# Moving the router of a mixture-of-experts layer one chunk ahead of the shared expert

## What was changed

The logits of chunk c + 1, the transposes around them and the choice of its tokens move into the down tiles of chunk c. The transposes of the layer norm of chunk c + 1 move between the groups 2 to 5 of chunk c, for which its high and low parts get a second buffer, in memory that holds weights before they are split. The statistics, the rstd on GpSimd and the normalization move to group 0. The rounds of ranking are spread by a table, RANKED, over groups and down tiles; the last chunk has no round left after its groups. The transpose and the arithmetic that give the slots move ahead of the last down tile. No arithmetic is added or removed.

```diff
+    RANKED = {(0, 5): 2, (1, 0): 3, (1, 1): 3}
+    RANKED.update({(c, g): n for c in (2, 3) for g, n in ((0, 1), (1, 2))})
+    RANKED.update({(c, g): 2 if c < 3 else 4 for c in (1, 2, 3) for g in range(2, GS)})
+    RANKED.update({(0, GS + j): 2 for j in range(TPC)})
+    RANKED.update({(c, GS + j): n for c in (1, 2) for j, n in enumerate((2, 1, 1, 1))})
 ...
 @block.gpsimd          # after the low parts of sh_gate, sh_up and sh_down
             for c in range(NCH):
                 for g, r in enumerate(rows):
+                    if g == 0 and c + 1 < NCH:
+                        ln.gpsimd_rstd(pool, c + 1)
                     ...tensor_tensor(hidden_lo[0:r, g, :], ...)
-                    if g == 2 and c + 1 < NCH:
-                        ln.gpsimd_rstd(pool, c + 1)
 ...
 @block.tensor
+            logits_of(0)
             for c in range(NCH):
-                logits_of(c)
                 for g in range(GS):
                     need(pe, hidden_ready, n - 1)
                     ...gate and up products
+                        if c == 0 and g == 3 and name == "sh_gate":
+                            turn_keys(c)
-                    if g == 0:
+                    if c == 0 and g == 0:
                         turn_logits(c)
-                    if g == 3:
+                    if c >= 1 and g == 1:
                         turn_keys(c)
+                    if g >= TURN_AT and c + 1 < NCH:      # TURN_AT = 2
+                        ...
+                        ln.tensor_turn(pe, c + 1, g - TURN_AT)
                 for j in range(TPC):
-                    if c + 1 < NCH:
-                        ln.tensor_turn(pe, c + 1, j)
                     ...down product
+                    if j == 0 and c + 1 < NCH:
+                        logits_of(c + 1)
+                    if j == 1 and c + 1 < NCH:
+                        turn_logits(c + 1)
+                    if j == 2 and c + 1 == NCH:
+                        pe.wait_ge(rank_step, 2 * ROUNDS * NCH)
+                        pe.transpose(m.bank[EB][:, 0:E], kept[:, :], ...)
-            pe.wait_ge(rank_step, 2 * ROUNDS * NCH)
-            pe.wait_ge(y_added, NT - 1)
-            pe.transpose(m.bank[EB][:, 0:E], kept[:, :], ...)
 ...
 @block.vector
+            softmax_shift(0)
             for c in range(NCH):
-                softmax_shift(c)
                 for g in range(GS):
-                    if g == 2:
+                    if c == 0 and g == 2:
                         choose(c)
-                    if g == 3 and c + 1 < NCH:
+                    if g == 0 and c + 1 < NCH:
                         ln.vector_stats(dve, c + 1)
-                    if g == 4 and c + 1 < NCH:
-                        dve.wait_ge(xn_stored, 16 * (c + 2))
-                        ln.vector_normalize(dve, c + 1)
                     dve.tensor_tensor(hidden[n % 2][0:r, :], silu..., ...)
-                    if c >= 1 and g < 4:
-                        rank(c - 1, 8 + 2 * g, 10 + 2 * g)
-                    if g == 4:
-                        rank(c, 0, 2 if c + 1 < NCH else 3)
-                    if g == 5 and c + 1 == NCH:
-                        rank(c, 3, 7)
+                    if g == 0 and c + 1 < NCH:
+                        dve.wait_ge(xn_stored, 16 * (c + 2))
+                        ln.vector_normalize(dve, c + 1)
+                    if g > TURN_AT and c + 1 < NCH:
+                        ...
+                        ln.vector_lo(dve, c + 1, g - TURN_AT - 1)
+                    rank_some(c, g)
+                if c + 1 < NCH:
+                    ln.vector_lo(dve, c + 1, GS - TURN_AT - 1)
                 for j in range(TPC):
-                    if c + 1 < NCH:
-                        ln.vector_lo(dve, c + 1, j)
-                        rank(c, 2 + (3 * j + 1) // 2, 2 + (3 * j + 4) // 2)
-                    else:
-                        rank(c, 7 + 9 * j // 4, 7 + 9 * (j + 1) // 4)
                     add_y(TPC * c + j)
+                    if j == 1 and c + 1 < NCH:
+                        softmax_shift(c + 1)
+                    if j == 2 and c + 1 < NCH:
+                        choose(c + 1)
+                    rank_some(c, GS + j)
+                    if j == 2 and c + 1 == NCH:
+                        turn_slots()
```

More of the change, by code:

```diff
@@ L1418, in router_phase @@
     ln = LayerNorm(nc, m, arena, "ln4", buffers=1, first=1)
+    ln.buffers = 2
+    ln.lo.append(Arena(nc, m.stage_at).put("ln4_xt_lo1", [P, KT, CH], F32R))
+    ln.hi.append(Arena(nc, m.stage_at + 4 * GS * D).put("ln4_xt_hi1", [P, KT, CH], F32R))
     hidden = [arena.put(f"sh_hidden{i}", [P, CH], F32) for i in range(2)]
@@ L1440, in router_phase @@
     GATEB, UPB, DOWNB = (2, 3), (4, 5), (6, 7)
-    EB, TB = DOWNB
+    EB, TB = ln.banks
+    KEYB = [TB] + [EB] * (NCH - 1)
+    TURN_AT = 2
     SENTINEL = 2.0
     ROUNDS = CAP // 8
+    RANKED = {(0, 5): 2, (1, 0): 3, (1, 1): 3}
[3 more added lines that the diff above has]
+    RANKED.update({(c, GS + j): n for c in (1, 2) for j, n in enumerate((2, 1, 1, 1))})
+    assert sum(RANKED.values()) == NCH * ROUNDS
     s = nc.alloc_semaphore
@@ L1489, in _, with store_xn, store_scores @@
             sp.dma_start(a["out"][T:T + P, :], zero[:, 0:D]).then_inc(out_stored, 16)
-            for c in range(NCH):
[L1491 to L1496, removed]
+            def store_xn(c):
+                ln.wait_xn(sp, c)
+                sp.dma_start(xn_rows[:, TPC * c:TPC * (c + 1), :], ln.xn[:, :, :]).then_inc(xn_stored, 16)
+            def store_scores(c):
+                sp.wait_ge(scores_ready, c + 1)
+                sp.dma_start(score_rows[:, TPC * c:TPC * (c + 1), :], scores[:, :, 0:E]).then_inc(scores_stored, 16)
+            store_xn(0)
+            store_scores(0)
+            for c in range(NCH):
+                if c + 1 < NCH:
+                    store_xn(c + 1)
+                else:
                     sp.wait_ge(up_done, GS * NCH)
@@ L1503, in _ @@
                     sp.dma_start(out_rows[:, t, :], m.x[:, t, :]).then_inc(out_stored, 16)
+                if c + 1 < NCH:
+                    store_scores(c + 1)
             sp.wait_ge(xn_stored, 16 * (NCH + 1))
@@ L1538, in logits_of @@
                 ln.wait_lo(pe, c)
-                need(pe, y_added, TPC * c - 1)
                 product3(pe, m.bank[EB][0:E, :],
-                         [(gw_hi[:, k, :], gw_lo[:, k, :], ln.hi[0][:, k, :], ln.lo[0][:, k, :])
+                         [(gw_hi[:, k, :], gw_lo[:, k, :], ln.hi[c % 2][:, k, :], ln.lo[c % 2][:, k, :])
                           for k in range(KT)]).then_inc(logits_done, 1)
@@ L1545, in turn_logits @@
                 pe.wait_ge(logits_copied, c + 1)
-                need(pe, y_added, TPC * c)
                 for j in range(TPC):
@@ L1553, in turn_keys @@
                 for j in range(TPC):
-                    last = pe.transpose(m.bank[EB][0:E, j * P:(j + 1) * P], keys[:, j, :], m.ident[:, :])
+                    last = pe.transpose(m.bank[KEYB[c]][0:E, j * P:(j + 1) * P], keys[:, j, :], m.ident[:, :])
                 last.then_inc(keys_turned, 1)
             pe.wait_ge(w_ready["gate_w"], 1)
+            logits_of(0)
             for c in range(NCH):
-                logits_of(c)
-                hi, lo = ln.hi[0], ln.lo[0]
+                hi, lo = ln.hi[c % 2], ln.lo[c % 2]
                 for g in range(GS):
@@ L1572, in _ @@
                                   for k in range(KT)]).then_inc(done, 1)
-                    if g == 0:
+                        if c == 0 and g == 3 and name == "sh_gate":
+                            turn_keys(c)
+                    if c == 0 and g == 0:
                         turn_logits(c)
-                    if g == 3:
+                    if c >= 1 and g == 1:
                         turn_keys(c)
+                    if g >= TURN_AT and c + 1 < NCH:
+                        if g == TURN_AT + 1:
+                            pe.wait_ge(shifted, c + 1)
+                        if g == TURN_AT + (0 if c else 1):
+                            pe.wait_ge(keys_copied, c + 1)
+                        ln.tensor_turn(pe, c + 1, g - TURN_AT)
                 if c == 0:
@@ L1579, in _ @@
                 for j in range(TPC):
-                    if c + 1 < NCH:
-                        ln.tensor_turn(pe, c + 1, j)
                     t = TPC * c + j
                     if j == 0:
-                        pe.wait_ge(keys_copied, c + 1)
                         pe.wait_ge(hidden_lo_ready, GS * (c + 1) - 1)
@@ L1593, in _ @@
                     product3(pe, m.bank[DOWNB[t % 2]][:, :], terms[-1:], start=False).then_inc(y_done, 1)
-            pe.wait_ge(rank_step, 2 * ROUNDS * NCH)
-            pe.wait_ge(y_added, NT - 1)
-            pe.transpose(m.bank[EB][:, 0:E], kept[:, :], m.ident[0:E, 0:E]).then_inc(kept_turned, 1)
+                    if j == 0 and c + 1 < NCH:
[4 more added lines that the diff above has]
+                        pe.wait_ge(rank_step, 2 * ROUNDS * NCH)
```

(85 more changed lines are left out.)

## The computation

```python
def _L1_ffn_ref(hidden_states, gate_w, w_gate, w_up, w_down, sh_gate, sh_up, sh_down):
    H, F, E, TOP_K, CAP = 512, 352, 64, 6, 128           # shared width: 2 * F = 704
    x = hidden_states.reshape(-1, H)                     # layer norm of the residual
    scores = jax.nn.softmax(x @ gate_w.T, axis=-1)
    topk_w, topk_idx = jax.lax.top_k(scores, TOP_K)
    eid = topk_idx.reshape(-1)
    order = jnp.argsort(eid)                             # tokens of an expert, in order
    pos = ...                                            # place of a token in its expert
    valid = pos < CAP
    ...                                                  # the 64 experts on their tokens
    y = jnp.einsum('tkh,tk->th', out_exp.reshape(T, TOP_K, H), topk_w)
    gs = jax.nn.silu(hidden_states @ sh_gate.T)
    us = hidden_states @ sh_up.T
    return y + gs * us @ sh_down.T
x = x + _L1_ffn_ref(_layernorm(x, axis=-1), ...)
```

## Baseline

| | |
|---|---|
| median of three runs | 1881.22 us (1876.69 to 1886.66) |
| the profiled execution | 1878.89 us, span 1877.0 us |
| PE, DVE, ACT, POOL busy over the span | 90%, 58%, 37%, 33% |
| chain that ended last | DMA out_x<-e_y,row_out 22%, in the experts phase |
| PE busy in 1147.50:1206.70 (a chunk of the router phase) | 57.79 of 59.20 us, granted clock 1.00 |
| DVE busy in the same stretch | 45.30 us |
| PE busy in 1265.90:1322.00 (last chunk, without its logits) | 53.04 of 56.10 us, granted clock 0.97 |
| first gather of the experts phase | 1330.78 us |

### One profiled run, no edit

One profiled execution on the slowest core, in us unless ns is written; L12 is line 12 of the kernel. 1 busy time (PEld: TensorE's weight loads), 2 busy tenths in 40 slices (PEclk: granted clock), 3 DMA queues, 4 the chain that ended last, 5 costly groups with the idle time before them and its releaser, 6 DMA issues. The chain is left out here.

```text
span 1877.0 us, 22599 instructions
## 1 busy us (share of the span) xinstructions
PE 1693.2 (90%) x7201; PEld 1184.8 (63%) x7201; DVE 1097.0 (58%) x2379; ACT 697.1 (37%) x1316; POOL 623.2 (33%) x862
## 2 busy tenths in 40 slices
PE   6997999999997998898958999999799999999995
PEld 5885555555456666676746767676576666666663
DVE  5444766766635767666768567788544444444442
ACT  3120555555532453444432242212133333333332
POOL 3001433333640334333354141111223444334432
PEclk9997899999998999998978999999899999999998
DMA  7236356665423200000030021112699999999994
GB/s 249 105 123 184 100 150 170 177 167 156 110 61 131 116 1 1 1 1 1 1 110 1 0 69 48 46 40 105 213 338 339 330 316 342 329 333 333 338 331 105
DMA packets 120661, 284.80 MB, mean 152 GB/s; under 512 B 23457, under 2 KB 35233, under 8 KB 120289
## 3 DMA queue, kind: packets, MB, share of 16 engines
q1 hardware_dynamic: 106208, 247.71, 38.7%
q0 software_dynamic: 14336, 35.66, 9.0%
HBM read 224.03 MB, written 54.69 MB: 148 GB/s over the span
## 5 line engine op out<-in xcount | busy, mean ns | idle before, releaser
L1826 POOL DMA_INDIRECT out_x<-e_y,row_out x64 | 144.1, 2252 | 310.8 <-DVE row_out L1908 176.2
L830 ACT ACTIVATE probs<-bank 128x512 f32<-128x512 f32 (+3 forms) x384 | 167.8, 501 | 191.0 <-PE bank L778 189.3
L1096 PE MATMUL bank<-ln_xt_hi,gu_codes 128*128 128x512 f32 x352 | 151.3, 430 | 36.6 <-ACT gate_sum L1111 15.0
L753 PE MATMUL bank<-k_stack,q_stack 96*128 96x512 f32 (+3 forms) x384 | 148.4, 408 | 26.5 <-DMA k_stack<-qk_parts 14.6
L1861 PE MATMUL bank<-w_gate,xgt 128*128 128x352 f32 x512 | 163.6, 463 | 0.0
L1861 PE MATMUL bank<-w_up,xgt 128*128 128x352 f32 x512 | 161.9, 459 | 0.0
L873 DVE CUSTOM_DVE_ANT_0 masked_scores<-bank,wide_mask 128x128 bf16<-128x128 f32 (+3 forms) x256 | 116.3, 483 | 56.8 <-PE bank L753 55.9
L702 POOL TENSOR_SCALAR_AFFINE_SELECT probs<-probs 128x128 f32<-128x128 f32 x256 | 79.1, 325 | 201.2 <-ACT probs L830 197.3
L1908 DVE COPY row_out<-slot_rows 128x1 uint32<-128x1 uint32 x64 | 9.8, 152 | 228.5 <-DMA out_x<-e_y,row_out 228.5
L1097 PE MATMUL bank<-ln_xt_lo,gu_codes 128*128 128x512 f32 x352 | 143.2, 407 | 0.0
L778 PE MATMUL bank<-q_stack,k_stack 98*128 98x512 f32 (+3 forms) x384 | 141.5, 383 | 1.9 <-ACT probs L830 1.8
(11 more groups left out here) (242 smaller groups left out, 3817.5 us busy)
## 6 DMA issues: line engine op xcount, KB each, us to landing
w_gate<-in_w_gate SPq DMA_DIRECT2D x64, 704.0 KB, 6.7
w_up<-in_w_up SPq DMA_DIRECT2D x64, 704.0 KB, 8.4
w_down<-in_w_down SPq DMA_DIRECT2D x64, 512.0 KB, 9.0
q_stack<-qk_parts SPq DMA_DIRECT2D x96, 128.0 KB, 4.0
k_stack<-qk_parts SPq DMA_DIRECT2D x96, 128.0 KB, 4.1
w_down<-in_w_down SPq DMA_DIRECT2D x64, 192.0 KB, 9.7
qk_parts<-qk_stage_hi SPq DMA_DIRECT2D x32, 256.0 KB, 2.0
qk_parts<-qk_stage_lo SPq DMA_DIRECT2D x32, 256.0 KB, 2.3
```

Source lines behind the costliest of these rows:

```text
L753: pe.matmul(m.bank[MAXB[at % 3]][:, 0:cols], qs[slot][j][0:ROWS, q * P:(q + 1) * P], ks[slot][j][0:ROWS, half * CH:half * CH + cols], star ...
L830: act.activation(probs[u % PROBS][:, 0:cols], m.bank[EXPB[u % 3]][:, 0:cols], ACT.Exp, scale=scale).then_inc(exp_ready, 1)
L1096: pe.matmul(bank[:, :], gu[:, k, w], hi[:, k, :], start=True, stop=False)
L1826: pool.indirect_dma_start(out=a["out"][:, :], out_offset=bass.IndirectOffsetOnAxis(ap=row_out[e % YS][:, :], axis=0), in_=y[e % YS][:, :], ...
```

## Expected

TensorE was taken to bound the router phase: 30 us of new cost less 9.5 won makes 20.5, taken as 18 on 1881.2 because waits partly cancel. Predicted 1899 us, 1886 to 1909; slower by over 0.5% at 0.81.

## Measured

Change in run time: +0.89%.

The changed kernel takes 1898.56 us (median of five runs, 1891.24 to 1900.94) against 1878.27 us for the kernel before (five runs, 1872.79 to 1886.66): a ratio of 1.0089, 95% interval 1.0059 to 1.0118. By the ratio it is slower by about 17 us; the two medians lie 20.3 us apart.

A forecast was written before the change was run, and what follows sets the result against it.

The forecast's parts named there:

- TensorE bounds the phase, so the change can win only its idle time: Router phase: TensorE is busy 57.8 of 59.2 us of a chunk, so at most 9.5 us can be won.
- Chunk 0: the normalization waits for rstd, and rstd for sh_down_lo: Chunk 0, ahead of group 3: TensorE waits 9.5 us for the second hidden product, about 2 more for a lower clock.
- Chunk 1: rounds, statistics, rstd and normalization ahead of the second hidden product: Chunk 1: about 5 us of waiting, 2 for the clock, and 2 for logits behind the last low part.
- the wait for the logits behind the last low part: Chunk 1: logits wait behind the last low part, put at 2 us within that chunk's 9 us.
- Last chunk: four rounds a group (7.1 us) outlast a group of 5.7 us: Last chunk: the last down terms wait about 5.5 us, 2 more for the clock; 7.5 us in the sum.
- Small waits ahead of the logits of chunks 0 and 2: Chunks 0 and 2: small waits before logits cost 2 us.
- a cut of 2.5 for waits that cancel: Whole router phase: waits that follow one another partly cancel, so 20.5 us of net cost was taken as 18.
- The strongest way to the other side: Router phase: GpSimd's rstd and the rounds hide behind products, only idle time goes, and the kernel takes about 1873 us.

## Afterwards

### Why the prediction was right, and where its terms were off

The kernel became slower by 0.9%, about 17 us (the medians lie 20.3 apart), because TensorE, which sets the length of the router phase, got about 27 us of new waits and slow clock there and lost only about 10 us of old ones. The largest part, 12.0 us, comes from GpSimd's splitting of the shared expert's down weights (sh_down_lo, 7.0 us) in the first chunk. After the change TensorE needs VectorE's normalized rows there while GpSimd is still at that work, and GpSimd computes the rstd that VectorE waits for only behind it. From the start of the router phase to the logits of chunk 1 the changed kernel took 58.8 us, 55.2 with rstd computed first, and 48.4 with sh_down_lo moved to VectorE as well. The last had its rounds of ranking spread otherwise too; with that spreading and only rstd first it was 55.1.

- **TensorE bounds the phase, so the change can win only its idle time (put at 9.5 us at most).** Right. The waits of before, 3.06 us for a residual tile, 1.16 us twice ahead of the down tiles and the small ones, are gone with the 1.7 us of slow clock, and the end of the phase is 2.2 us shorter. In sum about 10.3 us came back, a little more than the bound, by small waits that it left out.
- **Chunk 0: the normalization waits for rstd, and rstd for sh_down_lo: 11.5 us.** Right in size, and the order of work it names is what stops VectorE in the changed kernel: TensorE waited 8.96 and 0.85 us and lost about 2.2 us at 1.2 GHz. The working was looser than its result. It had the wait end with the second hidden product, near 1115.5 us, where its own terms (1110.4, 3.5 and 2) make 1115.9 ahead of that product; the trace has TensorE wait first for the transposes of the normalized rows, which the change put ahead of group 3, and only the last 0.85 us for the product. The step that fell short is the reason, GpSimd's program order alone: that is only the outer layer. With rstd computed first, only 3.5 us came back; the four TENSOR_SCALARs of the normalization then took 8.3 us, one of them 5.0 and not 0.5, until the first tile of sh_down_lo had ended. They had started 0.9 us behind it, as the buffer they write was still being stored. With the normalization put ahead too, the 0.43 us instruction that makes the scores took 4.84 us, and TensorE waited 6.30 us for the keys. Only when sh_down_lo ran on VectorE (3.4 us) were the waits between the groups of that chunk gone. That kernel, in which the rounds of ranking were also spread otherwise, took 0.9958 of the time before (0.9932 to 0.9984) and 241.1 us from the start of the router phase to the first gather; with the same spreading, and sh_down_lo on GpSimd behind rstd, it took 0.9987 (0.9961 to 1.0012) and 248.0 us. The section Who interferes with whom of SBUF — State Buffer in the Trainium skill says that VectorE and GpSimd share a pair of ports to SBUF, the memory on the chip from which both work; that a VectorE instruction in a two-port mode, which tensor_scalar can have, contends with GpSimd for it, and one with two inputs in SBUF contends with what GpSimd reads; and that whoever issues first has the pair for its whole instruction while the other is blocked. The traces fit this: normalization and keys are TENSOR_SCALARs, the scores a TENSOR_TENSOR with both inputs in SBUF, and each was held up to the end of a tile of 5.6 to 5.7 us. Which mode a TENSOR_SCALAR ran in no trace here shows. Beside the same tiles MATCH_REPLACE8, MAX8 and a product with one input in PSUM kept their times.
- **Chunk 1: rounds, statistics, rstd and normalization ahead of the second hidden product: 9 us.** The place and the cause were right: TensorE waited 4.34 us there and lost 2.2 us of clock. Moving two rounds of ranking to an idle stretch of chunk 0 cut that wait to 0.81 us and the chunk from 64.5 to 59.4 us. The step that failed in size is the wait for the logits behind the last low part, put at 2 us: it was 0.6 us. The chunk cost 7.1 us.
- **Last chunk: four rounds a group (7.1 us) outlast a group of 5.7 us: 7.5 us.** Right: waits of 1.13 and 3.78 us and 2.2 us of clock, 7.1 us. With three rounds a group and two in each of the first two down tiles the last chunk took 6.3 us less.
- **Small waits ahead of the logits of chunks 0 and 2: 2 us.** Too high: they were 0.6 us each, 1.2 in sum.
- **The sum.** Forecast were 18 us, after a cut of 2.5 for waits that cancel; the waits and clock losses of the trace add up to 17.1, and the router phase grew by 16.5, from 246.5 to 263.0 us. The waits did not cancel: the terms were a little high one by one (30 against 27.4 us), and with both changes to the rounds in one kernel their gains of 5.1 and 6.3 us added up. So the cut had a wrong reason and made up for the high terms by luck. That 1899 us stand beside a median of 1898.56 is in part luck too: the 18 us were added to 1881.2, and the kernel before took 1878.27 in these runs.

The strongest way to the other side, that rstd and the rounds hide behind products after all and the kernel takes 1873 us, did not come in this kernel. The kernel with sh_down_lo on VectorE reached it, at 1871.89 us (median of ten, beside 1881.41 for the kernel before), but that took another engine for one instruction and another spreading of the rounds.

### What to carry to other kernels

When work moves ahead on an engine that keeps its program order, list what the engine and its suppliers still have to do at the new place: here a 7 us instruction that runs once, and had nothing urgent behind it, became the longest wait. Where VectorE and GpSimd both work from SBUF, removing one wait can hand the same hold to the next instruction, so look for single instructions that last several times their usual time, and move the long one to the other engine. And spread filler work, such as rounds of ranking, so that its sum in each group stays under the group's products; four rounds of 1.77 us in 5.7 us were one too many.

### What the runs showed of the hardware that was not expected

- The hold between the engines showed in five kernels on three different instructions: the keys in the kernel before (5.14 us and not 0.25), a tile of the normalization in the two with rstd first (5.0 and 5.1 and not 0.54), and the scores in the two with the normalization first as well (4.84 and 4.88 and not 0.43). Each ended with the 128x2560 tile of GpSimd's sh_down_lo, which itself kept its 5.6 to 5.7 us. VectorE did this tile and the 64x512 one behind it in 2.82 and 0.68 us, and GpSimd was the one held then: a split of 128x512 that takes it 1.3 us lasted 3.17.
- A wait of TensorE of 3.06 us in the kernel before was followed by a granted clock of 0.58 over 4.0 us, and waits of 3.78 us and more in the changed kernel by 0.50 over about 5 us. Waits up to 1.25 us that began at full clock left it there. The wait of 2.99 us at the start of the router phase was followed by 1.2 GHz (0.50 over the first 5 us) in four of the nine kernels and by full clock in five, with the same instructions around it, which in one of them lengthened the phase by about 1.3 us. What decides that was not tried.
